# Cross-attention in a two-layer decoder: rows of maxima turned onto partition 0, block copies between the exponentials, variance moved

### Which function is being tuned?

```python
q, k, v = heads(x @ Wq + bq), heads(ctx @ Wk + bk), heads(ctx @ Wv + bv)   # 16 heads of 16
scores = einsum('bhqd,bhkd->bhqk', q, k) / 4        # x0: -1e9 where the mask is 0
out = einsum('bhqk,bhkd->bhqd', softmax(scores), v) # x1: then out @ Wo + bo
x = layernorm(x + out)
```

### What was edited?

- `max_rows`: each head's column of maxima is turned by a product of its own onto partition 0 (four products per group of four heads, four groups per sample, instead of two products per half of the heads). ScalarE writes the negated row of 400 straight into partition 0 of `q2b`. The DMAs of L291 are gone, and the lower keys move to the odd rows.
- `block_queries` on ScalarE: the four copies for sample s+2 stand behind the exponentials of units 2, 3 and 4 instead of at the turn's end.
- The lower queries are sent by DMA per sample instead of per pair.
- x0: the residual sum moves from VectorE to GpSimd; the variance (`moments`) comes five heads later. x1: the output product of a pair, its residual and its norm all come in the same odd turn, the output product in bank 7 ahead of unit 3.

```diff
 # DMA queue
-    def max_rows(s, gp):
-        sp.wait_ge(sem("x_mr"), 2 * s + gp + 1)
-        sp.wait_ge(sem("x_q2b"), s + 1)
-        for j in range(4):
-            sp.dma_start(xa["q2b"][s % 2][1:2, j, 2 * gp:2 * gp + 2].bitcast(F32), xa["mr"][j:j + 1].bitcast(F32)).then_inc(sem(f"x_m{gp}"), 16)
+    def lower_queries(s):
...
+        for e in range(2):
+            sp.dma_start(xa["q2"][1::2, e::2, b].bitcast(F32), xa["qs"][64 * e:64 * e + 64, :, S * b:S * b + S]).then_inc(sem(f"x_q2_{b}"), 16)
 # ScalarE
-    def max_rows(s, gp):
-        act.wait_ge(sem("x_msp"), 2 * s + gp + 1)
-        if s or gp:
-            act.wait_ge(sem("x_m0" if gp else "x_m1"), 64 * (s + gp))
-        nc.scalar.activation(xa["mr"][:].rearrange("p g q -> p (g q)"), PB[0:4, 7, 0:ST], ACT.Copy, scale=-1.0).then_inc(sem("x_mr"), 1)
+    def max_rows(s, gr):
+        act.wait_ge(sem("x_msp"), 4 * s + gr + 1)
+        act.wait_ge(sem("x_q2b"), s + 1)
+        nc.scalar.activation(xa["q2b"][s % 2][0:1, :, gr], PB[0:1, 7, 0:2 * ST].rearrange("p (j q) -> p j q", j=4), ACT.Copy,
+                             scale=-1.0).then_inc(sem("x_mr"), 1)
...
         exponentials(s, 0)
         if t:
             keep_outputs(s - 1)
-        max_rows(s, 1)
+        max_rows(s, 2)
         exponentials(s, 1)
+        max_rows(s, 3)
...
+        if t + 2 < B:
+            block_queries(s + 2, 0)
         exponentials(s, 3)
         if t + 1 < B:
             max_rows(s + 1, 0)
+        if t + 2 < B:
+            block_queries(s + 2, 1)
         exponentials(s, 4)
+        if t + 1 < B:
+            max_rows(s + 1, 1)
         if t and t + 2 < B:
             context_values(s + 2, 0, 7)
+        if t + 2 < B:
+            block_queries(s + 2, 2, 3)
         exponentials(s, 5)
...
-        if t + 2 < B:
-            block_queries(s + 2)
 # TensorE
-    def max_rows(s, gp):
-        pe.wait_ge(sem("x_mx"), 16 * s + 8 * gp + 8)
-        free(7, "x_mr", 2 * s + gp + 1)
-        for g in range(2):
-            h = 8 * gp + 4 * g
-            ins = nc.tensor.matmul(PB[0:4, 7, S * g:S * g + S], xa["mx"][:, s % 2, h:h + 4], identR[0:S, 0:S], start=True, stop=True)
+    def max_rows(s, gr):
+        pe.wait_ge(sem("x_mx"), 16 * s + 4 * gr + 4)
+        free(7, "x_mr", 4 * s + gr + 1)
+        for j in range(4):
+            h = 4 * gr + j
+            ins = nc.tensor.matmul(PB[0:1, 7, S * j:S * j + S], xa["mx"][:, s % 2, h:h + 1], identR[0:S, 0:S], start=True, stop=True)
         ins.then_inc(sem("x_msp"), 1)
 # scores, ahead of units 0 and 3
-    pe.wait_ge(sem(f"x_m{gp}"), 64 * (s + 1))
+    pe.wait_ge(sem("x_mr"), 4 * s + 2 * gp + 2)
 # GpSimd, x0: taken over from VectorE
+    def add_outputs(s):
+        g.wait_ge(sem("x_o"), s + 1)
+        g.wait_ge(sem("x_xb"), s + 1)
+        nc.gpsimd.tensor_tensor(res[:, s % 2], res[:, s % 2], xtok[:, s], ALU.add).then_inc(sem("x0_res"), 1)
 # VectorE, the loop
-        maxima(s + 1, range(7, 12))
+        if l == "x1" and odd is not None:
+            residual(odd)
+        maxima(s + 1, range(8, 12))
+        if l == "x0" and even is not None:
+            moments(even)
+        if l == "x1" and odd is not None:
+            moments(odd)
+        maxima(s + 1, range(12, 15))
         if l == "x0" and even is not None:
             normalize(l, even, lambda b: res[:, b])
+        if l == "x1" and odd is not None:
+            normalize(l, odd, lambda b: res[:, b])
```

More of the change, by code:

```diff
@@ L41 @@
 COLS_N = 663
-APART = 1556
+APART = 1756
 ROWS = dict(x0v=0, x1v=256, x1o=512, a1o=768, rb2=1024, rbias=1028, wpost=1029, tri4=1285, tri8=1301)
@@ L117, in build @@
                 oT=sb("xoT", [P, ST * 2], F32, st), mx=sb("xmx", [S, 2, XH], R, st),
-                mr=sb("xmr", [4, 2, S], R, st), rl=sb("xrl", [S, 2, XH], F32, st), mraw=wraw[0:S, 1184:1184 + S2P], bo=wraw[0:S, 0:D])
+                rl=sb("xrl", [S, 2, XH], F32, st), mraw=wraw[0:S, 1184:1184 + S2P], bo=wraw[0:S, 0:D])
             xa.update(qst=[xa["qH"], xa["qs"]])
@@ L268, in keys @@
                             sp.wait_ge(sem("x_sp"), 6 * (s - 2))
-                        for to, i, n in (("k2", 0, 0), ("k2", 1, 1), ("k3", 0, 0)):
+                        for to, i, n in (("k2", 0, 0), ("k2", 1, 1), ("k3", 1, 0)):
                             for e in range(2):
                                 sp.dma_start(xa[to][s % 3][i::2, e::2].bitcast(F32), xa["ks"][n][64 * e:64 * e + 64].bitcast(F32)).then_inc(sem("x_" + to), 16)
[L273 to L282, removed]
-                            for e in range(2):
-                                sp.dma_start(xa[to][i::2, e::2].rearrange("p m b q -> p m (b q)").bitcast(F32),
-                                             xa["qst"][half][64 * e:64 * e + 64].bitcast(F32)).then_inc(sem("x_" + to), 16)
@@ L287, in max_rows, with queries @@
-                    def max_rows(s, gp):
-                        sp.wait_ge(sem("x_mr"), 2 * s + gp + 1)
-                        sp.wait_ge(sem("x_q2b"), s + 1)
-                        for j in range(4):
-                            sp.dma_start(xa["q2b"][s % 2][1:2, j, 2 * gp:2 * gp + 2].bitcast(F32), xa["mr"][j:j + 1].bitcast(F32)).then_inc(sem(f"x_m{gp}"), 16)
+                    def queries(j):
+                        sp.wait_ge(sem("x_qH"), PAIRS * int(x[1]) + j + 1)
+                        if j:
+                            sp.wait_ge(sem("x_q1b"), 4 * (s0 + 2 * j))
+                        for i in range(2):
+                            for e in range(2):
+                                sp.dma_start(xa["q1"][i::2, e::2].rearrange("p m b q -> p m (b q)").bitcast(F32),
+                                             xa["qH"][64 * e:64 * e + 64].bitcast(F32)).then_inc(sem("x_q1"), 16)
@@ new lines, in lower_queries @@
+                    def lower_queries(s):
+                        b = s % 2
+                        sp.wait_ge(sem("x_qL"), s // 2 + 1)
+                        if s >= s0 + 2:
+                            sp.wait_ge(sem("x_q2b"), s - 1)
+                        else:
+                            sp.wait_ge(sem("x_q2set"), int(x[1]) + 1)
+                        for e in range(2):
+                            sp.dma_start(xa["q2"][1::2, e::2, b].bitcast(F32), xa["qs"][64 * e:64 * e + 64, :, S * b:S * b + S]).then_inc(sem(f"x_q2_{b}"), 16)
@@ L305, in _ @@
                     contexts(s0 + 2)
-                    queries(0, "q1", "q2")
+                    queries(0)
+                    lower_queries(s0)
                     keys(s0 + 1)
+                    lower_queries(s0 + 1)
                     if l == "x0":
                         masks(2)
-                    max_rows(s0, 0)
+                    queries(1)
                     if l == "x0" and LAYERS > 3:
                         load_weights("a1", [0])
-                    queries(1, "q1")
-                    keys(s0 + 2)
                     for s in range(s0, s0 + B):
@@ L317, in _ @@
                         if t in (2, 4):
-                            queries(t // 2 + 1, "q1")
-                        if t in (0, 2, 4):
-                            queries(t // 2 + 1, "q2")
-                        max_rows(s, 1)
-                        if t and t + 2 < B:
+                            queries(t // 2 + 1)
+                        if t + 2 < B:
                             keys(s + 2)
+                            lower_queries(s + 2)
                         if t + 3 < B:
                             contexts(s + 3)
-                        if t + 1 < B:
-                            max_rows(s + 1, 0)
                         if l == "x0" and t + 3 < B:
@@ L465, in block_queries @@
                     def block_queries(s):
-                        g.wait_ge(sem("x_q2"), 32 * (s // 2 + 1))
+                        g.wait_ge(sem(f"x_q2_{s % 2}"), 32 * (s // 2 + 1))
                         if s >= s0 + 2:
@@ L486, in _ @@
                     split_context(s0 + 2)
+                    if l == "x0":
+                        penalty(2)
                     g.wait_ge(sem("quarter"), 1)
@@ L489, in _ @@
                     lower_queries(1)
-                    if l == "x0":
-                        penalty(2)
                     for s in range(s0, s0 + B):
@@ L494, in _ @@
                         even = (t - 2) // 2 if t >= 2 and t % 2 == 0 else None
+                        odd = (t - 3) // 2 if t >= 3 and t % 2 else None
+                        if l == "x0":
+                            bias(t)
+                        elif even is not None:
+                            bias(even)
                         if t + 1 < B:
                             block_queries(s + 1)
[L497 to L507, removed]
+                        if l == "x0" and 2 < t + 2 < B:
+                            penalty(s + 2)
+                        if l == "x0" and t:
+                            add_outputs(s - 1)
+                        if l == "x0" and even is not None:
+                            deviation(l, even)
```

(122 more changed lines are left out.)

### What did one profiled run look like?

How to read it: one execution, slowest core, us unless ns; L and a number is a source line. 1 busy time by engine, 2 the same in 40 slices (tenths; PEclk the granted TensorE clock), 3 DMA queues, 4 the chain that set the end, 5 groups by cost and what they waited for, 6 DMA issues and landing times.

```text
span 1065.3 us, 16721 instructions
## 1 busy us (share of the span) xinstructions
PE 853.6 (80%) x6304; PEld 760.8 (71%) x6304; DVE 587.6 (55%) x1134; ACT 378.8 (36%) x669; POOL 378.7 (36%) x229
## 2 busy tenths in 40 slices
PE   3998667777886959999677989886777778778994
PEld 3888556666665959999666778676566666668994
DVE  3766543434441353787676865655544456337886
ACT  3433434443433623345012131223355444312331
POOL 2522503242522222432046496953113232023441
PEclk9977879888986869999888999997799889859998
DMA  6101332323201211120010000014323221010110
GB/s 201 47 0 48 86 107 65 86 83 87 63 15 63 79 40 40 40 79 2 0 35 1 1 1 0 21 36 121 81 58 81 69 70 44 1 59 30 45 44 31
DMA packets 33398, 54.89 MB, mean 52 GB/s; under 512 B 6972, under 2 KB 26204, under 8 KB 32208
## 3 DMA queue, kind: packets, MB, share of 16 engines
q1 hardware_dynamic: 32790, 51.31, 16.6%
q10 hardware_dynamic: 542, 2.68, 0.8%
HBM read 30.34 MB, written 0.82 MB: 29 GB/s over the span
## 4 chain that ended last, share of the span: by engine, by line
PE 59%; DVE 17%; issue 10%; ACT 5%; SPq 4%; POOL 3%; DMA 2%; DVEq 0%; POOLq 0%; ACTq 0%
PE PB L1448 33%; PE PB L1614 5%; PE PB L1657 4%; PE PB L1893 3%; PE PB L1641 3%; PE PB L1642 3%; PE PB L1874 2%; DVE xn L967 2%; PE PB L1639 2%; SPq L291 1%; SPq L271 1%; DVE kg L1328 1%; SPq L284 1%; ACT ksH L654 1%; POOL vp L550 1%
## 5 line engine op out<-in xcount | busy, mean ns | idle before, releaser
L1614 PE MATMUL PB<-k,q1b 128*100 128x362 f32 x256 | 99.8, 400 | 74.4 <-issue 29.4
L763 ACT ACTIVATE xp<-PB 128x800 f32<-128x800 f32 (+1 forms) x96 | 80.5, 839 | 160.9 <-PE PB L1642 160.6
L1614 PEld LDWEIGHTS PB<-k,q1b 128*100 128x100 f32 x256 | 46.8, 184 | 101.0 <-issue 43.8
L1156 DVE TENSOR_REDUCE xmx<-PB 100x1 fp32r<-100x361 f32 x128 | 65.6, 530 | 63.3 <-PE PB L1614 61.7
L1641 PE MATMUL PB<-q1b,k 128*128 128x400 f32 (+1 forms) x192 | 75.7, 394 | 9.8 <-DMA q2b<-xmr 8.1
L1260 DVE TENSOR_TENSOR hL<-h,hH 128x400 fp32r<-128x400 f32 x64 | 62.9, 995 | 23.8 <-ACT hH L853 23.8
L1642 PE MATMUL PB<-q2b,k 128*128 128x400 f32 (+1 forms) x192 | 74.0, 386 | 0.0
L424 POOL TENSOR_TENSOR cL<-craw,cH 128x768 fp32r<-128x768 f32 x16 | 29.1, 1819 | 124.2 <-ACT cH L645 124.2
L550 POOL TENSOR_TENSOR vp<-a1v,rows 100x4096 f32<-100x4096 f32 x8 | 68.5, 8558 | 1.9 <-ACT a1v L882 1.9
L1153 DVE CUSTOM_DVE_ANT_0 slotH<-PB,pen 100x361 fp32r<-100x361 f32 x64 | 34.1, 533 | 58.7 <-PE PB L1614 58.6
L1448 PE MATMUL PB<-xH,slotH 128*128 128x256 f32 (+3 forms) x136 | 43.1, 317 | 25.0 <-DVE xL L1043 13.8
(11 more groups left out here) (290 smaller groups left out, 2567.1 us busy)
## 6 DMA issues: line engine op xcount, KB each, us to landing
k<-ksH SPq DMA_DIRECT2D x64, 181.0 KB, 3.1
f0raw<-we_dram SPq DMA_DIRECT2D x8, 1024.0 KB, 4.6
craw<-ctxT_dram SPq DMA_DIRECT2D x16, 384.0 KB, 4.1
k<-ksL SPq DMA_DIRECT2D x32, 181.0 KB, 3.1
f1raw<-wf_dram SPq DMA_DIRECT2D x12, 384.0 KB, 3.1
q<-qstH SPq DMA_DIRECT2D x32, 100.0 KB, 2.3
wraw<-wx_dram SPq DMA_DIRECT2D x5, 512.0 KB, 3.5
q2b<-xmr SPq DMA_DIRECT2D x128, 0.8 KB
```

What stands on the lines that cost most here:

```text
L763: nc.scalar.activation(xa["p"][0:CHUNK[c], c, 2 * gp:2 * gp + 2].rearrange("p g j q -> p g (j q)"), PB[0:CHUNK[c], bank:bank + 2, 0:2 * ST ...
L1156: ins = nc.vector.tensor_reduce(at, sc, AX.X, ALU.max)
L1614: nc.tensor.matmul(PB[0:S, h % 2, 0:NK], xa["q1b"][s % 3][:, h % 4, h // 4], xa["k2"][s % 3][:, h // 4], start=True, stop=True).then_inc(s ...
```

### What were the times without the change?

| | |
|---|---|
| time, median of 3 (lowest to highest) | 1063.4 us (1058.76 to 1063.61) |
| profiled execution: its time, its span | 1067.1 us, 1065.3 us |
| mean granted TensorE clock | 0.887 of full speed |
| busy: TensorE, VectorE, ScalarE, GpSimd | 853.6, 587.6, 378.8, 378.7 us |
| share of the chain that ended last: PE, DVE, issue, ACT, SPq, DMA | 59%, 17%, 10%, 5%, 4%, 2% |

### What was expected?

TensorE was taken to bound both cross-attentions. Pauses 29.4 us, clock 12 and DMA waits 10, less 15 for turning products, gave 36 us, of which 32 were kept: 1031 us predicted, range 1012 to 1050.

### What happened to the run time?

New time over old: 0.9479, so faster.

The changed kernel takes 1006.93 us (median of 4, 1004.53 to 1010.09) against 1063.51 us before: ratio 0.9479, 95% interval 0.9439 to 0.952, 56.6 us less. The direction was right; the size was not, the range of 1012 to 1050 us ends 5 us above the time.

What follows compares the result with a forecast made beforehand.

Steps and rivals of the forecast that it cites:

- The main cause: Turn's end in the cross-attentions: TensorE idles for ScalarE's four `q1b` copies, 29.4 us in all, removed nearly whole by moving them.
- The clock's share: Behind each pause, 48 products of the values take 2.23 instead of 1.24 us; 12 us comes back over some twelve pauses.
- the moved residual sum and the regrouped norms: Residual on GpSimd and x1's norms: said to shorten tails, given no time in the sum.
- closer turns would meet VectorE's maxima more often: Loop turns: reason for keeping 32 us of the summed 36 us gain.
- The rows of maxima: Loop starts and ends: ScalarE row replaces DMA waits, 10 of 15.3 us gained; extra turning products on TensorE cost 15 us.
- The way to a slower kernel: ScalarE stands at a row of maxima ahead of exponentials, 3 us in each of 16 turns: about 1078 us; slower, chance 0.07.

### Why was the prediction right in direction and too small?

**The main cause was named, and it held.** Four copies of queries stood at the turn's end on ScalarE, and TensorE's next product, which reads them, stood idle for them in ten pauses, 29.4 us in all. Moving them between the exponentials, and nothing else, took the kernel before from about 1063.3 to 1024.67 us; moving them back in the changed kernel took it from 1006.93 to 1058.39 us. So this move is worth 38.6 us as the first part and 51.5 us as the last, of 56.6 us in all. The prediction's sum had 41 us for it (29.4 us of pauses and 12 us of clock).

**The clock's share was mis-sized inside that term.** The 12 us came from one group of products behind each pause, the 48 products of the values, 2.23 instead of 1.24 us. With the copies alone TensorE's busy time fell from 853.6 to 830.3 us at the same 6304 instructions, 23.3 us. That group gave 8.8 us of it (50.1 to 41.2 us), so other products had run slow too. Idle time fell only by 20.6 us (211.7 to 191.1): the pauses went, but the DMAs that carry the maxima then held TensorE up 25.2 instead of 15.3 us. The two errors nearly cancel, which is luck. Three turns of x0 had a granted clock of 0.84 to 0.91 before and 1.00 after. The Trainium skill says in "TensorE: Matmul & The Clock Gate", section "What's actually happening", that "the default state is throttled, and activity releases the throttle"; the trace agrees, with the slow products behind the pauses and a full clock in those turns of the changed kernel.

**The step that failed: VectorE's order was left off the sum, and VectorE was counted as a loss.** The prediction gave no time to the moved residual sum and the regrouped norms, which it said shorten tails off the sum, and it cut 36 us to 32 because closer turns would meet VectorE's maxima more often. Both were wrong. With the copies alone the waits for maxima stayed at 29.4 us, against 29.6 us before; with copies and rows of maxima moved, the kernel took 1030.42 us, close to the 1031 us predicted, and the rest of the change gave another 23.5 us where the sum had nothing. The larger part of that, 14.9 us, lies in x0's loop (160.3 to 145.4 us from the first product of the values to the last), and there it is VectorE's order. In the changed kernel TensorE's waits for maxima are 10.3 us. With x0's variance and sum back in their old places on VectorE, head 7 behind the lower keys, and x1's variance ahead of its last heads, they were 29.8 us and the kernel took 1034.28 us, some 25 us longer. In the profiles, whose spans differ by 29.6 us, 13.3 us of that is busy time (842.8 against 829.5 us) and the rest idle time. In x0, where this run has the old order, the loop is 17.6 us longer, so there the cause is shown; x1's order in the run is not that of the kernel before, so its share stays open. What stands between two maxima on VectorE stood on TensorE's path: with the variance ahead of head 7, TensorE sat idle 2.35 us at one product. The trace before showed 74.4 us of idle time ahead of the products of maxima, of which only 29.4 us were "issue"; of the rest, 29.6 us were waits for VectorE's maxima. Part by part, the copies were forecast to give 41 us and gave 38.6 us, the rows of maxima to lose 5 us and lost 5.7 us, and the rest to lose 4 us and gave 23.5 us.

**The rows of maxima were rightly put down as a small loss, for the wrong reason.** The sum had 10 us gained from the DMAs that carried them and 15 us paid for the products that turn them, 5 us lost. Put alone into the kernel before, they cost 10.4 us; on top of the copies 5.7 us (1030.42 against 1024.67 us). The products are cheap, as the trace after shows:

```profile
197.06 0.35 PE L1635 MATMUL PB<-identR,xmx 100*1 100x100 f32 x4
197.26 0.37 PE L1626 MATMUL PB<-k,q1b 128*100 128x362 f32 x1
```

Four of them hold up the next product by 0.20 us, 0.05 us each; the 0.35 us shown reach past the start of that product. So did the 0.26 us for two in the trace before, which the prediction halved: they start at 216.92 us and the next product at 217.01 us. So 12 more in each of 16 samples cost an estimated 10 us, not 15. The Trainium skill gives in "TensorE: Matmul & The Clock Gate", section "Wait — 56ns, not 53.3ns?", the columns over 2.4 GHz and about 2.5 ns from one product's start to the next at the full clock, an estimate of 44 ns for 100 columns; the trace's 50 ns are near that. What was missed is a wait: the bank that takes the rows is the one that keys and values need next, and TensorE stood 22.7 us in all for ScalarE's reading of it, 1.1 us at a time. On the other side the DMA waits that fell away were 25.2 us once the copies had moved, more than the 10 us counted. That the loss still came out near 5 us is luck. What the new wait costs in the end was not isolated; no kernel with another bank was run.

**The way to a slower kernel did not come.** The prediction feared that ScalarE would stand at a row of maxima ahead of the exponentials, 3 us in each of 16 turns. In the changed kernel ScalarE waited 3.1 us, once, for GpSimd's block of queries ahead of such a row, and 0.8 us in all for the turning products. It was TensorE that waited for ScalarE.

**The lead-ins**, the keys, values and first maxima ahead of each loop, look like a gain between the two traces, but with their old order put back the kernel took 1009.45 us, within the spread of the changed kernel (1004.53 to 1010.09 us): what became faster there came from the rest.

### What carries over to other kernels?

Copies that the next turn's first product reads are better placed between the exponentials of this turn than behind the last of them: moving the same work on the same engine was worth 38.6 us as the first part and 51.5 us as the last. Where the bounding engine's idle time has a named and an unnamed part, count both: here TensorE's waits for VectorE's maxima, 29.6 us before, fell to 10.3 us once a variance of 1.3 us, a sum of 0.42 us and one maximum stood elsewhere on VectorE, and a run with such work back in their way took some 25 us longer. Price a pause by the busy time of the turn behind it and not by one group: products slowed by the clock count as busy, and here all products together gave 23.3 us where one group gave 8.8 us.

### What did the runs show that was not expected?

- With the rows of maxima alone the mean granted clock was 0.905 to 0.909, against 0.887 to 0.901 in the runs of the kernel before, while the kernel became 10.4 us slower, and busy time fell only from 853.6 to 850.0 us. The mean clock of a kernel does not rank kernels by time.
- The value of a part depends on the others. With the pauses in place, the rest of the change, VectorE's order among it, gave 15.3 us (1073.72 us with the rows of maxima alone, 1058.39 us with all but the copies); once the copies had moved, the same rest gave 23.5 us.
- A row of 400 on one partition took ScalarE 0.48 us, and the rows of 200 on four partitions before took 0.31 us, for half the elements on each partition.
